# A prologue in another order, with the weight comparisons on GpSimd and filler matmuls on TensorE

### What is the reference?

```python
def ternary_quant(w):
    s = jnp.mean(jnp.abs(w))
    q = jnp.clip(jnp.round(w / s), -1.0, 1.0) * s
    return w + jax.lax.stop_gradient(q - w)
...
q = _rope_interleaved(q, cos, sin)
k = _rope_interleaved(k, cos, sin)
...
p1 = jax.nn.softmax(s1, axis=-1); o1 = p1 @ v
p2 = jax.nn.softmax(s2, axis=-1); o2 = p2 @ v
attn = o1 - lam * o2
rms = jax.lax.rsqrt(jnp.mean(attn * attn, axis=-1, keepdims=True) + EPS)
x = x + (attn * rms * gamma * (1.0 - LAMBDA_INIT)).reshape(b, t, H * 2 * HD) @ Wo.T
...
h1 = layernorm(x) @ w1q.T; h3 = layernorm(x) @ w3q.T
x = x + (silu(h1) * h3) @ w2q.T
```

### What was edited?

VectorE: the lambda products move from the start to the end of the prologue; the low halves of x move between the splits for Q and for K; the sums for Wv, Wo and w2 and the scaling of Wo move behind the rotation; it takes over the two subtractions of the rotated queries from GpSimd; the scale of Wv is worked out alone, ahead of the others. GpSimd gets all ternary comparisons, each in three passes: four for w1 and w3 in the prologue, three for w2 in the first iteration; w2 is loaded into the room of another tile. TensorE sums Wq and Wk before it transposes x, transposes the first maxima two pairs of scores later, and runs matmuls that nobody reads (`keep_busy`): 32 behind the projections, two behind each of 15 pairs of scores, and three at each of four places of the first iteration.

```diff
+DOWN_AT = (4, 7, 11)
...
-        w2_raw = late[0:HB, 2 * EC * HPAD:2 * EC * HPAD + NB * E].rearrange("p (m e) -> p m e", m=NB)
-        below = late[:, 2 * EC * HPAD + NB * E:2 * EC * HPAD + NB * E + NB * E]
-        raw_at = 2 * EC * HPAD + 2 * NB * E
+        below = late[:, 2 * EC * HPAD:2 * EC * HPAD + HPAD]
+        early = gT[:, :, :, :].rearrange("p a m t -> p (a m t)").bitcast(F32)
+        w2_raw = early[:, 0:NB * E].rearrange("p (m e) -> p m e", m=NB)
+        w2_low = early[:, NB * E:NB * E + 2 * E]
+        raw_at = 2 * EC * HPAD + HPAD
...
-            return ROPE * (b - 1) + 2 + n
+            return ROPE * (b - 1) + n
...
-            for done, value, side, part in ((cast_done, 2, 0, 0), (cast_done, 4, 1, 0), (rope_step, 2, 0, 1),
-                                            (first_rope, 14, 1, 1)):
+            for done, value, side, part in ((cast_done, 2, 0, 0), (cast_done, 4, 1, 0), (first_rope, 14, 0, 1),
+                                            (first_rope, 16, 1, 1)):
                 sp.wait_ge(done, value)
                 write_part(side, part)
...
+                    if i == 0 and k == 0 and m in PV_SLOTS:
+                        keep_busy(3)
...
+            def keep_busy(n):
+
+                for _ in range(n):
+                    pe.matmul(o_bank[:, :], wqk_parts[:, 0, 0, 0, :], wqk_parts[:, 0, 0, :, :], start=True, stop=True)
+
...
-            for c in range(EC):
-                dense("X1T", c, 0)
-
             pe.wait_ge(qk_abs, 1)
             for c in range(EC):
                 mm = pe.matmul(o_bank[:, :], ones[:, :], raw[:, c, :], start=(c == 0), stop=(c == EC - 1))
             mm.then_inc(qk_sum_ready, 1)
+            for c in range(EC):
+                dense("X1T", c, 0)
             for j in range(4):
                 pe.wait_ge(qk_split, 2 if j < 2 else 4)
                 dense("QK", j, 0)
 
-            pe.wait_ge(abs_done, 6)
-            pe.matmul(o_bank[:, 0:5], ones[:, :], abs_sums[:, 0:5], start=True, stop=True).then_inc(scale_ready, 1)
+            keep_busy(32)
+            pe.wait_ge(wv_summed, 1)
+            pe.matmul(o_bank[:, 3:4], ones[:, :], abs_sums[:, 3:4], start=True, stop=True).then_inc(scale_ready, 1)
             pe.wait_ge(vo_split, 2)
             for h in range(2):
                 dense("V", h, 0)
+            pe.wait_ge(abs_done, 5)
+            pe.matmul(o_bank[:, 0:5], ones[:, :], abs_sums[:, 0:5], start=True, stop=True).then_inc(scale_ready, 1)
+            for m in range(3):
+                scores(0, 0, m)
             pe.wait_ge(setup, 1)
-            for m in range(SLOTS):
-                scores(0, 0, m)
-            dense("MT", 0, 0)
-            for u in range(SLOTS, AHEAD):
+            pe.wait_ge(vo_unit, 3)
+            for u in range(3, AHEAD):
                 scores(0, u // 8, u % 8)
+                if u == SLOTS + 2:
+                    dense("MT", 0, 0)
+                keep_busy(2)
             iteration(0, True, True, False, False)
             pe.wait_ge(vo_split, 4)
-            pe.wait_ge(ternary, 3)
+            pe.wait_ge(ternary, 7)
...
-                            act.wait_ge(ternary, 3)
+                            act.wait_ge(ternary, 4)
...
-            act.wait_ge(lam_sum, 3)
-            act.activation(lam_e[:, :], lam_s[:, :], ACT.Exp).then_inc(lam_exp, 1)
...
+            act.wait_ge(lam_sum, 3)
+            act.activation(lam_e[:, :], lam_s[:, :], ACT.Exp).then_inc(lam_exp, 1)
...
-            dve.wait_ge(ld_w["small"], 32)
-            dve.tensor_tensor(lam_p[:, 0], lam_v[:, 0], lam_v[:, 1], ALU.mult).then_inc(lam_sum, 1)
-            dve.tensor_tensor(lam_p[:, 1], lam_v[:, 2], lam_v[:, 3], ALU.mult).then_inc(lam_sum, 1)
-            dve.wait_ge(lam_sum, 2)
-            dve.tensor_reduce(lam_s[:, :], lam_p[:, :, :], AX.X, ALU.add).then_inc(lam_sum, 1)
-
...
-            for c in range(EC):
-                xh_low(0, c)
...
-
-            dve.wait_ge(ld_w["vo"], 32)
-            for c in range(EC):
-                dve.tensor_scalar(wo_raw[:, c, :], wo_raw[:, c, :], gcol[:, 0:1], 1.0 - LAMBDA_INIT, ALU.mult,
-                                  ALU.mult).then_inc(wo_scaled, 1)
+                if side == 0:
+                    for c in range(EC):
+                        xh_low(0, c)
+
+            dve.wait_ge(ld_w["w13"], 32)
             dve.wait_ge(abs_done, 1)
-            dve.tensor_reduce(abs_sums[:, 3:4], wv_raw.rearrange("p c e -> p (c e)"), AX.X, ALU.add,
-                              apply_absolute_value=True).then_inc(abs_done, 1)
-            dve.wait_ge(wo_scaled, 2)
-            dve.tensor_reduce(abs_sums[:, 4:5], wo_raw.rearrange("p c e -> p (c e)"), AX.X, ALU.add,
-                              apply_absolute_value=True).then_inc(abs_done, 1)
-            dve.wait_ge(ld_w["tern"], 48)
             for w in range(2):
                 dve.tensor_reduce(abs_sums[:, w:w + 1], w13_raw[:, w].rearrange("p c h -> p (c h)"), AX.X, ALU.add,
                                   apply_absolute_value=True).then_inc(abs_done, 1)
-            dve.tensor_reduce(abs_sums[0:HB, 2:3], w2_raw.rearrange("p m e -> p (m e)"), AX.X, ALU.add,
-                              apply_absolute_value=True).then_inc(abs_done, 1)
 
...
-            for a in range(2):
-                v = roped_even[:, 1, :] if a == 0 else raw[:, 3, :]
-                dve.wait_ge(cast_done, 2 + a + 1)
-                dve.tensor_tensor(parts[:, 1, 1, a, :], v, parts[:, 1, 0, a, :], ALU.subtract).then_inc(first_rope, 1)
-
+            for side in range(2):
+                for a in range(2):
+                    v = roped_even[:, side, :] if a == 0 else raw[:, 2 * side + 1, :]
+                    dve.wait_ge(cast_done, 2 * side + a + 1)
+                    dve.tensor_tensor(parts[:, side, 1, a, :], v, parts[:, side, 0, a, :], ALU.subtract).then_inc(first_rope, 1)
+
+            dve.wait_ge(ld_w["small"], 32)
+            dve.wait_ge(ld_w["vo"], 32)
+            dve.tensor_reduce(abs_sums[:, 3:4], wv_raw.rearrange("p c e -> p (c e)"), AX.X, ALU.add,
+                              apply_absolute_value=True).then_inc(wv_summed, 1)
+            for c in range(EC):
+                dve.tensor_scalar(wo_raw[:, c, :], wo_raw[:, c, :], gcol[:, 0:1], 1.0 - LAMBDA_INIT, ALU.mult,
+                                  ALU.mult).then_inc(wo_scaled, 1)
             dve.wait_ge(scale_ready, 1)
-            dve.tensor_scalar(unscale[:, 0:2], o_bank[:, 3:5], 1.0 / HALF_SUM, FLOOR, ALU.mult, ALU.max).then_inc(vo_unit, 1)
+            dve.tensor_scalar(unscale[:, 0:1], o_bank[:, 3:4], 1.0 / HALF_SUM, FLOOR, ALU.mult, ALU.max).then_inc(vo_unit, 1)
             dve.wait_ge(vo_unit, 1)
-            dve.reciprocal(upscale[:, 0:2], unscale[:, 0:2]).then_inc(vo_unit, 1)
+            dve.reciprocal(upscale[:, 0:1], unscale[:, 0:1]).then_inc(vo_unit, 1)
             dve.wait_ge(vo_unit, 2)
             split_high(wv_raw, wv_parts[:, 0], 0, vo_split)
             dve.wait_ge(vo_split, 1)
             split_low(wv_raw, wv_parts[:, 0], wv_parts[:, 1], 0, vo_split)
+            dve.wait_ge(wo_scaled, 2)
+            dve.tensor_reduce(abs_sums[:, 4:5], wo_raw.rearrange("p c e -> p (c e)"), AX.X, ALU.add,
+                              apply_absolute_value=True).then_inc(abs_done, 1)
+            dve.wait_ge(ld_w["w2"], 16)
+            dve.tensor_reduce(abs_sums[0:HB, 2:3], w2_raw.rearrange("p m e -> p (m e)"), AX.X, ALU.add,
+                              apply_absolute_value=True).then_inc(abs_done, 1)
+            dve.tensor_tensor(lam_p[:, 0], lam_v[:, 0], lam_v[:, 1], ALU.mult).then_inc(lam_sum, 1)
+            dve.tensor_tensor(lam_p[:, 1], lam_v[:, 2], lam_v[:, 3], ALU.mult).then_inc(lam_sum, 1)
+            dve.wait_ge(lam_sum, 2)
+            dve.tensor_reduce(lam_s[:, :], lam_p[:, :, :], AX.X, ALU.add).then_inc(lam_sum, 1)
+
+            dve.wait_ge(scale_ready, 2)
+            dve.tensor_scalar(unscale[:, 1:2], o_bank[:, 4:5], 1.0 / HALF_SUM, FLOOR, ALU.mult, ALU.max).then_inc(vo_unit, 1)
+            dve.tensor_scalar(scales[:, :], o_bank[:, 0:3], 1.0 / (HIDDEN * E), None, ALU.mult).then_inc(setup, 1)
+            dve.wait_ge(vo_unit, 3)
+            dve.reciprocal(upscale[:, 1:2], unscale[:, 1:2]).then_inc(vo_unit, 1)
+            dve.wait_ge(setup, 1)
+            dve.tensor_scalar(half[:, :], scales[:, :], 0.5, None, ALU.mult).then_inc(setup, 1)
+            dve.tensor_scalar(neg_half[:, :], scales[:, :], -0.5, None, ALU.mult).then_inc(setup, 1)
+            dve.tensor_tensor(s13[:, :], scales[:, 0:1], scales[:, 1:2], ALU.mult).then_inc(setup, 1)
+            dve.wait_ge(vo_unit, 4)
+            split_high(wo_raw, wo_parts[:, 0], 1, vo_split)
+            dve.wait_ge(setup, 4)
+            dve.scalar_tensor_tensor(out=out_scale[:, :], in0=s13[:, :], scalar=4.0, in1=scales[:, 2:3],
+                                     op0=ALU.mult, op1=ALU.mult).then_inc(setup, 1)
+            dve.wait_ge(vo_split, 3)
```

(57 more changed lines are left out.)

### What did one profiled run look like?

How to read it: one execution, slowest core, us unless ns; L and a number is a source line. 1 busy time by engine, 2 the same in 40 slices (tenths; PEclk the granted TensorE clock), 3 DMA queues, 4 the chain that set the end, 5 groups by cost and what they waited for, 6 DMA issues and landing times. The chain is left out here.

```text
span 964.3 us, 18239 instructions
## 1 busy us (share of the span) xinstructions
PE 846.7 (88%) x6150; PEld 319.2 (33%) x6150; DVE 839.3 (87%) x1531; ACT 732.0 (76%) x1379; POOL 612.3 (64%) x1238
## 2 busy tenths in 40 slices
PE   4338998899999999999999998999999999999847
PEld 2102232233333432333333333343333333333334
DVE  4998899898999999999999999899999999996224
ACT  2106898787988898789978898889978898879603
POOL 1102776587757786688667885778658875437622
PEclk9656999999999999999999999999999999999969
DMA  6320021201220122003120122012010221000000
GB/s 199 103 72 1 3 88 51 63 2 48 87 67 2 57 88 59 21 2 106 49 68 2 57 89 77 3 56 89 24 56 2 89 68 45 3 24 1 23 22 22
DMA packets 41918, 47.93 MB, mean 50 GB/s; under 512 B 3894, under 2 KB 34402, under 8 KB 41826
## 3 DMA queue, kind: packets, MB, share of 16 engines
q1 hardware_dynamic: 41826, 46.76, 15.2%
HBM read 29.45 MB, written 17.30 MB: 48 GB/s over the span
## 5 line engine op out<-in xcount | busy, mean ns | idle before, releaser
L799 DVE TENSOR_REDUCE row_max<-bank 128x1 f32<-128x512 f32 x1024 | 644.0, 681 | 48.0 <-PE bank L524 45.3
L665 ACT ACTIVATE probs<-bank 128x512 f32<-128x512 f32 x1024 | 558.5, 599 | 85.0 <-PE bank L514 79.4
L514 PE MATMUL bank<-q_stack,k_stack 32*128 32x512 f16 x1024 | 249.6, 389 | 27.4 <-DVE row_max L799 13.6
L535 PE MATMUL o_bank<-probs,v_sb 128*17 128x512 f32 x2048 | 271.7, 603 | 1.1 <-ACT o_sb L690 1.1
L524 PE MATMUL bank<-k_stack,q_stack 32*128 32x512 f16 x1024 | 217.0, 396 | 30.4 <-DVE row_max L799 25.4
L524 PEld LDWEIGHTS bank<-k_stack,q_stack 32*128 32x128 f16 x1024 | 52.0, 91 | 266.0 <-ACT probs L665 118.3
L1132 POOL TENSOR_TENSOR o_rms<-o_ms,minus_half 128x8 f32<-128x8 f32 x64 | 106.2, 1659 | 5.0
L593 PE MATMUL bank<-x2T,t 128*114 128x512 f16 x384 | 101.8, 393 | 4.2 <-DVE x2T L850 1.5
L514 PEld LDWEIGHTS bank<-q_stack,k_stack 32*128 32x128 f16 x1024 | 64.1, 91 | 85.4 <-ACT probs L665 31.6
L1147 POOL TENSOR_TENSOR gT<-x1n,gT 114x512 f16<-114x512 f32 x48 | 55.5, 1157 | 34.8 <-ACT gT L730 34.8
L699 ACT COPY max_rows<-bank 8x512 f16<-8x512 f16 x64 | 36.6, 572 | 40.2 <-PE bank L568 39.4
(11 more groups left out here) (120 smaller groups left out, 990.6 us busy)
## 6 DMA issues: line engine op xcount, KB each, us to landing
q_stack<-stack_q SPq DMA_DIRECT2D x64, 128.0 KB, 2.2
k_stack<-stack_k SPq DMA_DIRECT2D x64, 128.0 KB, 2.3
x_pre<-in_x SPq DMA_DIRECT2D x8, 512.0 KB, 3.9
stack_q<-parts SPq DMA_DIRECT2D x8, 512.0 KB, 2.8
stack_k<-parts SPq DMA_DIRECT2D x8, 512.0 KB, 3.2
q_stack<-max_rows SPq DMA_DIRECT2D x256, 2.0 KB
x_res<-in_x SPq DMA_DIRECT2D x8, 512.0 KB, 4.1
out<-x SPq DMA_DIRECT2D x8, 512.0 KB, 3.5
```

The source lines that it names most:

```text
L514: pe.matmul(bank[:, :], k_stack[rows, q, chunk * P:chunk * P + P], q_stack[rows, q, :], start=True, stop=True).then_inc(st_ready, 1)
L535: mm = pe.matmul(o_bank[32 * slot:32 * slot + VD + 1, :], v_sb[:, b % 2, c, head, :], probs[:, q % 2, c, slot, :], start=(c == 0), stop=(c ...
L665: act.activation(probs[:, q % 2, chunk, 2 * pair + j, :], banks[BANK["ST", 16 * q + n]][:, :], ACT.Exp, scale=exp_unit).then_inc(exp_done, 1)
L799: dve.tensor_reduce(row_max[:, q % 2, m // 2, max_slot(m, j):max_slot(m, j) + 1], banks[BANK["S", 16 * q + 2 * m + j]][:, :], AX.X, ALU.ma ...
```

### How long did it take before?

| what | us |
|---|---|
| median of 3 runs (lowest, highest) | 968.5 (967.14, 971.43) |
| the profiled execution, and its span | 966.4, 964.3 |
| busy: TensorE, VectorE, ScalarE, GpSimd | 846.7, 839.3, 732.0, 612.3 |
| the same as shares of the span | 88%, 87%, 76%, 64% |
| first of the score matmuls begins | 46.31 |
| first row maximum begins | 51.33 |
| mean granted clock of TensorE, whole span | 0.954 |

### What was predicted before the run?

The prediction took one long VectorE chain in the first 75 us as the bound. Earlier maxima save 12 us, the removed stall makes it 14.5, filler may give 1 more: 953.5 us, from 948.5 to 959.5.

### Did it help?

New time over old: 0.9924, so faster.

The changed kernel takes 961.65 us (median of 7 runs, 956.09 to 963.99), beside 968.5 us for the kernel before on the same chip: a ratio of 0.9924, 95% interval 0.9899 to 0.995. That is some 7 us instead of the 15 us that were forecast. The profiled execution took 961.61 us and its span is 959.8 us.

What follows compares the result with a forecast made beforehand.

Steps and rivals of the forecast that it cites:

- The start of the row maxima: Prologue, VectorE: with earlier projections and rotation, the row maxima begin near 39 us instead of 51.33, 12 us saved.
- The stall: Prologue, VectorE: transposing the first maxima later should remove a wait of 2.33 us, bringing the saving to 14.5 us.
- The term that failed: TensorE, early in the kernel: matmuls without a reader raise the granted clock earlier, which may give 1 us.
- A second step: Behind the prologue: nothing is touched except GpSimd's first pass, so what the prologue saves should reach the end.
- Its sentence on a slower outcome: Prologue: row maxima stretch beside GpSimd, about 10 us, and filler at half clock adds 7: 974 us; chance of slower 0.02.
- GpSimd's comparisons: Ternary comparisons on GpSimd, three passes each: about 4.5 us each, four in all, mostly hidden behind 36 row maxima.

### What of the prediction held, and which step failed

The forecast was 953.5 us: 12 us from an earlier start of the row maxima, 2.3 us from a stall that goes, 1 us from filler that raises the clock. The kernel took 961.65 us, above the stated range of 948.5 to 959.5.

**The main cause of the shortfall is the matmuls without a reader.** With all of them taken out of the changed kernel it took 952.53 us (0.9857 of before, 0.984 to 0.9873), within 1 us of the forecast; with them 961.65 (0.9924, 0.9899 to 0.995). The two intervals do not meet. Put alone into the kernel before they made it slower, 975.65 us, 1.006 of it (1.0036 to 1.0083). The reordering and the move to GpSimd are worth 14 to 15 us, and these matmuls, the filler for short, take about half of that back.

**The start of the row maxima was right.** The sum put it near 39 us instead of 51.33, and it came at 38.28. Its parts hold as well: the projections of Q and K began at 15.01 us (14.5 forecast, 18.41 before) and the rotation at 18.94 (19.4 forecast, 28.14 before). Without GpSimd's subtractions beside it no step of the rotation stretched: 0.68 us (0.69 for one) where one had taken 1.64.

**The stall was right in kind and a little too large.** The later transposition of the first maxima was to remove a wait of 2.33 us. Where no filler stood between the scores, VectorE still waited 0.72 us there, so 1.6 us went. The start, 12 us by the forecast, gave 13. At the end of the first iteration the kernel without filler was 14.6 us ahead of the kernel before (153.65 against 168.24 us). That this comes so near the 14.5 us of the forecast is in part luck, because the two errors nearly cancel.

**The term that failed is the filler: forecast at 1 us of gain, measured at 6 to 9 us of cost** (6.5 by the two ratios to the kernel before, 9.1 by the medians, 961.65 less 952.53). No run shows the gain. The step behind it was that more work on TensorE would raise its clock. With two fillers behind each pair of scores the granted clock was 0.50 from 42 to 82.5 us, although TensorE was shown busy for all of the 20 us from 45 to 65. In the changed kernel without filler it rose at about 76 us. At 0.50 two fillers took 1.03 us and the two scores behind them 0.61 more, with an overlap, so a pair came every 1.51 us, while VectorE needs 1.20 for two maxima (14 took 8.46 us). TensorE had half of its time to spare in that stretch (2.33 and 3.02 of 5 us busy without filler there), and the filler turned spare time into the path.

A second step failed with it: that nothing behind the prologue is touched except GpSimd's first pass, so that what the prologue saves reaches the end. The change puts twelve of the matmuls into the first iteration. There little was to spare: without filler TensorE was busy for 9.4 of 10 us at 0.50 in that stretch (64 to 74 us). Four stretches of 1.46 us of filler came on top, and the first iteration went from 92.1 to 97.6 us; with no filler at all it took 92.0.

The prediction did hold this price. Its sentence on a slower outcome had "filler at half clock adds 7", without saying from which rows, but tied to row maxima that stretch beside GpSimd, so that it came only together with something unlikely. It needed a chance of its own: in the trace of the kernel before, TensorE was busy for 9.59 of the 10 us from 80 to 90 us at a granted clock of 0.50, so being shown as busy did not bring the full clock there either.

The Trainium skill, in "TensorE: Matmul & The Clock Gate", section "What's actually happening", says that the throttled level is the default and that activity releases it. By that rule alone the filler should have raised the clock. The runs agree only in part: with four fillers a pair the clock was 1.00 and pairs came every 1.29 us, with two it stayed at 0.50. The Trainium skill, in "Perfetto Trace Analysis", section "Identifying the Most-Contended Engine", warns that the busy share of matmuls is no good measure of how close TensorE is to its peak, because pipelined instructions look smaller in the trace. The rows here bear out the warning in another way: 5.00 of 5 us were shown busy at half the clock.

**GpSimd's comparisons were mis-sized but did not matter much.** They were put at 4.5 us each; the passes took 2.00, 1.99 and 1.63 us, some 5.7 us with the gaps. They stayed hidden: with no filler, 14 row maxima took 8.46 us beside a GpSimd that was busy almost throughout, 0.60 us each as before, and the first iteration took 92.0 us with all of them on GpSimd. With the comparisons taken out and the filler left in, the stretch from the first maximum to the first exponential was no shorter (26.85 against 26.53 us); the first iteration was 1.6 us shorter, and whether that is the comparisons or the clock, which rose 3.7 us sooner in that execution, is not shown.

**What stays open.** How the filler's loss divides between its three places. With only the 32 matmuls behind the projections kept the kernel took 955.02 us, between the kernel with all and the one with none, and its interval overlaps both. Without the twelve of the first quad alone it took 958.67 us, an interval that overlaps the changed kernel's, and its first iteration lost 2.0 us and not 5.5; in that execution the clock also fell to 0.50 for 3.5 us twice in the loop, in the changed kernel's once, and in that without filler not at all. And the second iteration took from 105.6 to 110.0 us in these executions, with and without filler, by how long the clock stayed at 0.50 after TensorE's wait at its start (none to some 16 us); this widens the spread of the times by a few us and is not explained. Why four fillers a pair went with the full clock and two did not is not shown either; that kernel ran twice (950.79 and 960.45 us).

### What carries over to other kernels?

Work added to keep an engine busy has to fit into the engine's idle time at the slower clock: add its time at the level that the trace shows there, and compare with the pace of the engine it feeds (here 1.51 against 1.20 us). Read from the granted clock, not from the busy share, whether it does what it is for; here too little filler cost its price and bought no clock. Test each part of a bundled change alone: this one without its filler was worth about twice the whole (952.53 against 961.65 us, from 968.5).

### What did the runs show of the hardware?

- TensorE's granted clock stayed at 0.50 for 40 us in which it was shown as busy nearly without a gap: 22 us of pairs of scores on 32 rows with two matmuls of 128 x 512 behind each, then the start of the first iteration. With four such matmuls a pair, in one execution, it went to 1.00, and it fell to 0.50 again in the first iteration. Four of them took 1.04 us at 1.00, two 1.03 us at 0.50.
- A VectorE step of 128 x 2 that began beside two GpSimd fills (128 x 2736 and 114 x 1536 float16, 10.69 to 14.39 us) took 2.43 us instead of 0.17 and ended with them, at 14.40 us. VectorE's row maxima kept their 0.60 us beside GpSimd's comparisons. The Trainium skill, "GPSIMD Engine Reference", section "Specifications", says that GpSimd shares its ways into SBUF with VectorE and that some of VectorE's instructions contend, those with two SBUF inputs among them. The rotation before the change agrees: its product of two tiles took 1.64 us beside GpSimd's subtraction and 0.68 alone.
